# Opening loads as f32, two row tiles projected ahead, T4 loaded in three parts, and rows transposed by DMA

### Which function is being tuned?

```python
x = layernorm(x + attn(x))     # x [4, 4096, 1024] f32
x = layernorm(x + ffn(x))
# attn: q, k, v = x @ W_attn + b_attn; 16 heads of 64
#   w = softmax(q k^T / 8 / temperature + slope_h * (k - q), causal)
#   return (w v) @ W_proj + b_proj
# ffn (W ternary, s per output):
#   h = silu(x @ w1.T * s1) * (x @ w2.T * s2)     # 4096 wide
#   h = gelu(h @ h1.T * s)                        # 4096 x 4096
#   h = gelu(h @ h2.T * s)                        # 4096 x 4096
#   return h @ w3.T * s3
```

### What does the change do?

In the opening, the first two blocks of x (1 MB and 1 MB of bf16, here 2 MB and 2 MB of f32) and W_k are loaded as f32 from SyncE's queue into staging tiles, and VectorE casts them to bf16; before, GpSimd's queue cast them on the way. W_k comes in two halves of columns. TensorE takes both blocks against the first half, chunk by chunk, and then against the second; K of block 2 moves ahead of V of block 0. The identity and the masks are loaded later. The fill of ones in V_all comes after the casts.

For row tiles 1 and 2, the products of the projection over its first seven chunks (28 in all) are placed one by one in the last head's steps; the projection itself does only the last chunk of these tiles. The 16 turns on TensorE and ScalarE's copies of them are gone. Tiles 0 to 7 are transposed by DMA from x2bf in SBUF. The rows of the second pass are cast from f32 to bf16 in DRAM by one DMA at gate step 20 of the first pass, and transposed by one DMA where they were loaded before. The load of T4 is three loads of five chunks, each waited for where its first chunk is used.

```diff
-    return (k(0) + k(1) + v(0) + v(1) + k(2) + v(2) + k(3) + v(3) + q(0) + v(4) + q(1) + v(5)
+    return (k(0)[:4] + k(1)[:4] + k(0)[4:] + k(1)[4:] + k(2) + v(0) + v(1) + k(3) + v(2) + v(3)
+            + q(0) + v(4) + q(1) + v(5)
...
 NPT = 8
+AHEAD = 10
...
-    x2fm_scr = scratch("x2fm_scr", [8, 128, NT], BF16)
+    x2b_scr = scratch("x2b_scr", [NT // 2, C], BF16)
...
+    xs0 = at("xs0", 16 * KB, [128, 8, 512], F32)
+    xs1 = at("xs1", 32 * KB, [128, 8, 512], F32)
+    Wks = at("Wks", 48 * KB, [128, 8, C], F32)
...
-        for c in range(8):
-            e.wait_ge(wk_in[c], 32)
-            for oc in range(8):
-                mm = e.matmul(bank(oc), Wk[:, c, 128 * oc:128 * oc + 128], xb[0][:, c, :],
-                              start=(c == 0), stop=(c == 7))
+        def opening_groups(c, j, half):
+            for oc in range(4):
+                mm = e.matmul(bank(4 * j + oc), Wk[:, c, 512 * half + 128 * oc:
+                                                   512 * half + 128 * oc + 128],
+                              xb[j][:, c, :], start=(c == 0), stop=(c == 7))
                 if c == 7:
                     mm.then_inc(qkv_mm, 1)
-        for g in range(8, NEARLY):
+
+        for c in range(8):
+            for j in range(2):
+                e.wait_ge(first_ok, 3 * c + 2 + j)
+                opening_groups(c, j, 0)
+        for j in range(2):
+            for c in range(8):
+                if j == 0:
+                    e.wait_ge(first_ok, 24 + c + 1)
+                if c == 0:
+                    for oc in range(4):
+                        evicted(4 * j + oc)
+                        e.matmul(bank(4 * j + oc), Wk[:, 0, 512 + 128 * oc:640 + 128 * oc],
+                                 xb[j][:, 0, :], start=True, stop=False)
+                else:
+                    opening_groups(c, j, 1)
...
+
+        def ahead(k):
+
+            kc, t, nh = (k // 4, 1 + k // 2 % 2, k % 2)
+            if k == 0:
+                e.wait_ge(wp_in, 16)
+                e.wait_ge(yn_ok, 4 * 7)
+                e.wait_ge(p1_red, NP1 * H)
+                e.wait_ge(mrow_ok, H)
+            if kc == 4 and k % 4 == 0:
+                e.wait_ge(wp_in, 32)
+            e.matmul(bank(2 * (t - 1) + nh), y_sb[:, kc, 128 * t:128 * t + 128],
+                     Wp_sb[:, kc, 512 * nh:512 * nh + 512], start=(kc == 0), stop=False)
...
                 for i in range(BT[st], BT[st + 1]):
                     pv(h, i)
+                if h == H - 1 and 0 <= st - AHEAD < 28:
+                    ahead(st - AHEAD)
 
         def project(t, pairs):
+            if t in (1, 2):
+                pairs = (7,)
...
                     mm.then_inc(pj_mm, 1)
 
-        def turn(t):
-            e.wait_ge(x2bf_ok, t + 1)
-            if t >= 2:
-                e.wait_ge(fm_ok, t - 1)
-            b = 6 + t % 2
-            for c in range(8):
-                mm = e.transpose(psum_bf[0:128, 1024 * b + 128 * c:1024 * b + 128 * (c + 1)],
-                                 x2bf[t % 3][:, 128 * c:128 * c + 128], id_bf[:])
-            mm.then_inc(tr_mm, 1)
-
...
-            if t >= 7:
-                if t == 8:
-                    e.wait_ge(y_ev, 4 * H)
-                turn(t - 7)
             if t % 4 == 0:
                 e.wait_ge(yn_ok, 8 * 4 + t // 4 + 1)
             project(t, range(8))
...
+                if k == A22 and hr % 32 == 16 and c % 5 == 0 and c < 15:
+                    e.wait_ge(t4_ld[c // 5], 16 * (hr // 32 + 1))
...
-            if li == 1:
-                e.wait_ge(t_ld[T4], 16 * (p + 1))
...
-                e.wait_ge(fm_ok, 8)
+                for i in range(3):
+                    e.wait_ge(fm_in[i], 16 * len(range(i, 8, 3)))
...
-                    if p == 0 and idx == 0 and ts == 1:
-                        turn(9)
...
-        def turned(t):
-            e.wait_ge(tr_mm, t + 1)
-            src = psum_bf[0:128, 1024 * (6 + t % 2):1024 * (7 + t % 2)]
-            if t < 8:
-                dst = x2fm_p[:, :, 128 * t:128 * t + 128]
-            else:
-                dst = fm_q[(t - 8) // 4][:, :, 128 * (t % 4):128 * (t % 4) + 128]
-            e.copy(dst, src.rearrange("p (c m) -> p c m", m=128)).then_inc(fm_ok, 1)
...
+        for c in range(8):
+            e.wait_ge(wk_in[c], 48)
+            e.tensor_copy(xb[0][:, c, :], xs0[:, c, :]).then_inc(first_ok, 1)
+            e.tensor_copy(Wk[:, c, 0:512], Wks[:, c, 0:512]).then_inc(first_ok, 1)
+            e.tensor_copy(xb[1][:, c, :], xs1[:, c, :]).then_inc(first_ok, 1)
+        for c in range(8):
+            e.wait_ge(wk2_in[c], 16)
+            e.tensor_copy(Wk[:, c, 512:C], Wks[:, c, 512:C]).then_inc(first_ok, 1)
+        e.wait_ge(first_ok, 32)
+        e.memset(V_all[:, :, :, 64:96], 1.0).then_inc(dv, 1)
+        n.up()
...
-        for c in range(8):
-            e.dma_start(out=xb[0][:, c, :], in_=x_blk[0, c]).then_inc(wk_in[c], 16)
-            e.dma_start(out=Wk[:, c, :],
-                        in_=W_attn[128 * c:128 * c + 128, C:2 * C]).then_inc(wk_in[c], 16)
...
-        block(1)
+        e.wait_ge(srow_ok, 1)
+        e.dma_start(out=s_scr[:], in_=srow_t[:]).then_inc(srow_st, 16)
+        e.wait_ge(srow_st, 16)
+        e.dma_start(out=sbc[:], in_=s_scr[:]
+                    .rearrange("a (p b) -> (a p) b", p=128)).then_inc(sbc_in, 16)
+        e.wait_ge(wk2_in[1], 16)
+        block(2)
         weights(Wv, 2, wv_in)
-        block(2)
         block(3)
         weights(Wq, 0, wq_in)
...
             if t >= 3:
-                e.wait_ge(tr_mm, t - 2)
+                e.wait_ge(fm_in[t % 3], 16 * (t // 3))
...
         for t in range(16):
-            cast(t)
+            if t < 8:
+                cast(t)
+            else:
+                e.wait_ge(x2_ok, t + 1)
...
+                if p == 0 and idx == 20:
+                    for i in range(4):
+                        e.wait_ge(x2_st[i], 16 * 4)
+                    e.dma_start(out=x2b_scr[:], in_=x2_scr[1024:2048, :]).then_inc(x2b_st, 16)
...
-        e.dma_start(out=id_bf[:], in_=ident[:]).then_inc(const_in, 16)
-        e.dma_start(out=m1_sb[:], in_=mask1_in[:]).then_inc(const_in, 16)
-        e.dma_start(out=m2_sb[:], in_=mask2_in[:]).then_inc(const_in, 16)
...
+        for c in range(8):
+            rows = W_attn[128 * c:128 * c + 128, C:2 * C]
+            e.dma_start(out=xs0[:, c, :], in_=x_blk[0, c]).then_inc(wk_in[c], 16)
+            e.dma_start(out=Wks[:, c, 0:512], in_=rows[:, 0:512]).then_inc(wk_in[c], 16)
+            e.dma_start(out=xs1[:, c, :], in_=x_blk[1, c]).then_inc(wk_in[c], 16)
+        for c in range(8):
+            rows = W_attn[128 * c:128 * c + 128, C:2 * C]
+            e.dma_start(out=Wks[:, c, 512:C], in_=rows[:, 512:C]).then_inc(wk2_in[c], 16)
...
+        e.dma_start(out=id_bf[:], in_=ident[:]).then_inc(mask_in, 16)
+        e.dma_start(out=m1_sb[:], in_=mask1_in[:]).then_inc(mask_in, 16)
+        e.dma_start(out=m2_sb[:], in_=mask2_in[:]).then_inc(mask_in, 16)
...
-        for i in range(2):
-            e.wait_ge(fm_ok, 12 + 4 * i)
-            e.dma_start(out=x2fm_scr[:, :, 1024 + 512 * i:1536 + 512 * i].rearrange("c p m -> p c m"),
-                        in_=fm_q[i][:]).then_inc(fm_st, 16)
+            if 5 <= t < 13:
+                e.wait_ge(x2bf_ok, t - 4)
+                e.dma_start_transpose(out=x2fm_p[:, :, 128 * (t - 5):128 * (t - 4)],
+                                      in_=x2bf[(t - 5) % 3][:]).then_inc(fm_in[(t - 5) % 3], 16)
...
-            for k, prod in ((T2, S2), (T1, S1), (T3, S3), (T4, A22)):
+            for k, prod in ((T2, S2), (T1, S1), (T3, S3)):
                 e.wait_ge(pm, pm_prod(32 * p + 15, prod))
                 e.dma_start(out=Tb[:, k, 0:15, :], in_=T_scr[k]).then_inc(t_ld[k], 16)
+            e.wait_ge(pm, pm_prod(32 * p + 15, A22))
+            for i in range(3):
+                e.dma_start(out=Tb[:, T4, 5 * i:5 * i + 5, :],
+                            in_=T_scr[T4, :, 5 * i:5 * i + 5]).then_inc(t4_ld[i], 16)
...
                 e.wait_ge(pm, pm_prod(last, A22))
-                e.dma_start(out=x2fm_p[:], in_=x2fm_scr[:, :, 1024:2048]
-                            .rearrange("c p2 m -> p2 c m")).then_inc(x2fm_in, 16)
+                e.wait_ge(x2b_st, 16)
+                e.dma_start_transpose(out=x2fm_p[:], in_=x2b_scr[:]).then_inc(x2fm_in, 16)
```

More of the change, by code:

```diff
@@ L154 @@
 FIRST_LOADS = (5, 8, 11, 12, 13, 14)
-TURNS = {1: (10, 11), 3: (12, 13), 5: (14, 15)}
 XS_TILE = list(range(6, 16)) + list(range(6))
@@ L321, in _build @@
     sqd = [at(f"sqd{i}", (44 + 2 * i) * KB, [128, C], BF16) for i in range(2)]
-    fm_q = [at(f"fm_q{i}", (76, 88)[i] * KB, [128, 8, 512], BF16) for i in range(2)]
     lnst = at("lnst", 68 * KB, [128, 4, 36], F32)
@@ L348, in _build @@
     wk_in = [sem(f"wk_in{c}") for c in range(8)]
+    wk2_in = [sem(f"wk2_in{c}") for c in range(8)]
+    first_ok = sem("first_ok")
+    mask_in = sem("mask_in")
     wv_in = sem("wv_in")
@@ L394, in _build @@
     x2bf_ok = sem("x2bf_ok")
-    tr_mm = sem("tr_mm")
```

(62 more changed lines are left out.)

### What does the profiler show before the change?

The page is one execution under the profiler, slowest core; times in us unless marked ns, Lnnn a source line. Parts: engine busy times, 40 slices in busy tenths (PEclk is TensorE's granted clock), DMA queues, the critical chain, the costliest instruction groups (busy, mean ns, idle before and its releaser), DMA issues.

```text
span 3377.3 us, 49265 instructions; the slowest of 8 cores (3369.3 to 3377.3 us)
## 1 busy us (share of the span) xinstructions
PE 3306.1 (98%) x15952; PEld 1522.2 (45%) x15952; DVE 1660.5 (49%) x2431; ACT 1087.9 (32%) x1917; POOL 428.1 (13%) x674
## 2 busy tenths in 40 slices
PE   7999999999999999999999999999999999999998
PEld 3444444444444444444444444444444444444443
DVE  2217888888884544545443333135454444333313
ACT  1223778777777421111111111021211111111101
POOL 1000122221112311000000000111100000000010
PEclk9999999999999999999999999999999999999999
DMA  9542122211114854565675545946445557646492
GB/s 163 105 94 81 55 76 72 53 34 25 34 31 88 205 85 67 89 119 99 119 178 95 100 85 102 194 79 125 77 81 106 112 107 156 136 82 103 83 182 74
DMA packets 140799, 333.56 MB, mean 99 GB/s; under 512 B 14279, under 2 KB 68680, under 8 KB 136716
## 3 DMA queue, kind: packets, MB, share of 16 engines
q0 software_dynamic: 89120, 213.79, 39.2%
q1 hardware_dynamic: 51436, 116.62, 10.8%
HBM read 479.20 MB, written 56.62 MB: 159 GB/s over the span
## 4 chain that ended last, share of the span: by engine, by line
PE 93%; DMA 3%; DVE 2%; issue 1%; ACT 1%; POOL 0%; DVEq 0%; ACTq 0%; POOLq 0%; SPq 0%
PE ps L642 45%; PE ps L694 13%; PE ps L578 7%; PE ps L541 6%; PE ps L515 6%; PE ps L490 6%; PE ps L762 4%; DMA Tb<-T_scr 2%; PE ps L592 1%; DMA Wv<-W_attn 1%; PE ps L500 1%; DVE Mparts L1019 1%; PE ps L748 1%; ACT PT L809 1%; PE ps L769 1%
## 5 line engine op out<-in xcount | busy, mean ns | idle before, releaser
L642 PE MATMUL ps<-Tb,ring 128*128 128x512 bf16 x4096 | 908.1, 380 | 11.6 <-DMA Tb<-T_scr 11.6
L642 PEld LDWEIGHTS ps<-Tb,ring 128*128 128x128 bf16 x4096 | 401.4, 98 | 498.0 <-issue 17.6
L809 ACT ACTIVATE PT<-ps 128x512 bf16<-128x512 f32 (+1 forms) x1088 | 570.5, 584 | 138.9 <-PE ps L541 113.9
L1019 DVE TENSOR_REDUCE Mparts<-ps 128x1 f32<-128x1024 f32 x384 | 459.9, 1220 | 62.1 <-PE ps L578 55.0
L694 PE MATMUL ps<-x2fm_p,ring 128*128 128x512 bf16 x2048 | 443.0, 379 | 0.0
L541 PE MATMUL ps<-Qh,Kh 68*128 68x512 bf16 (+7 forms) x1280 | 342.9, 341 | 10.3 <-ACT PT L809 7.3
L642 PE MATMUL ps<-Ra,ring 128*128 128x512 bf16 x1536 | 341.6, 379 | 0.0
L642 PE MATMUL ps<-Rb,ring 128*128 128x512 bf16 x1536 | 341.6, 379 | 0.0
L578 PE MATMUL ps<-Kh,Qh 68*128 68x512 bf16 (+1 forms) x1152 | 334.7, 366 | 6.6 <-DVE Mparts L1019 6.0
L515 PE MATMUL ps<-PT,V_all 128*65 128x512 bf16 (+12 forms) x1280 | 321.9, 341 | 3.3 <-ACT yst L832 1.2
L1260 DVE TENSOR_TENSOR u_t<-ps,p_t 128x512 f32<-128x512 f32 x64 | 44.3, 692 | 565.4 <-ACT p_t L923 526.6
(11 more groups left out here) (159 smaller groups left out, 2707.5 us busy)
## 6 DMA issues: line engine op xcount, KB each, us to landing
ring<-h1q POOLq DMA_DIRECT2D x128, 512.0 KB, 7.3
ring<-h2q POOLq DMA_DIRECT2D x128, 512.0 KB, 6.6
ring<-w1q POOLq DMA_DIRECT2D x64, 256.0 KB, 4.6
ring<-w2q POOLq DMA_DIRECT2D x64, 256.0 KB, 5.5
ring<-w3T POOLq DMA_DIRECT2D x32, 512.0 KB, 15.7
T_scr<-tst SPq DMA_DIRECT2D x30, 512.0 KB, 9.0
Tb<-T_scr SPq DMA_DIRECT2D x8, 1920.0 KB, 22.1
K_scr<-kst SPq DMA_DIRECT2D x16, 512.0 KB, 3.6
```

The source lines that it names most:

```text
L642: mm = e.matmul(bank(b), w[:, c, :], xT[:, c, :], start=(first and c == 0), stop=(c == 15), skip_group_check=not first)
L809: e.activation(PT[ti % NPT][:, q0:512], bank(4 + ti % 3, off=q0, n=512 - q0), ACT.Exp).then_inc(pt_ok, 1)
L1019: e.reduce_max(Mparts[:, j, chn:chn + 1], bank(2 * (g % 2), n=width), axis=AX.X).then_inc(p1_red, 1)
```

### How long did it take before?

| quantity | value |
|---|---|
| time, median of 3 runs (lowest, highest) | 3573.57 us (3380.86, 3818.52) |
| time of the profiled execution | 3378.85 us |
| its span | 3377.3 us (cores 3369.3 to 3377.3) |
| granted clock, every core | 0.996 or 0.997 of full speed |
| TensorE busy | 3306.1 us, 98% |
| VectorE busy | 1660.5 us, 49% |
| ScalarE busy | 1087.9 us, 32% |
| GpSimd busy | 428.1 us, 13% |
| first product starts at | 9.78 us |
| load of T4 (1920 KB), first pass | 1746.74 to 1774.13 us |
| load of the second pass's rows (2048 KB) | 32.8 us from issue to landing |
| products of w3 ahead of the second pass | 2141.87 to 2252.37 us |

### What was expected?

TensorE was taken to bound the kernel nearly everywhere; 10 (opening) + 11 (turns) + 2 (projection ahead) + 4 (T4) = 27 us gained, less 5 us for the gated layer's start, gave 3357 us from 3378.9 us, range 3336 to 3388 us.

### Did it help?

New time over old: 1.0025, so close to no change.

The changed kernel is slower by a little: its ratio to the kernel before is 1.0025, with a 95% interval from 1.0015 to 1.0036, which is 8.5 us of 3381 us. The medians of all 11 runs of each are 3392.5 us against 3381.6 us; some executions of either kernel have one die at a lower clock and take over 1.5% longer, and the ratios leave them out. I had forecast 3357 us and a gain of 0.65%.

A forecast was written before the change was run, and what follows sets the result against it.

The forecast's parts named there:

- 4 us of gain: Waits for Tb at T4's load, 11.6 us over both passes: about 2 us a pass saved, 4 in all.
- only the last third now has to be there: At T4's load: the last part of one product needs only the last third, saving about 2 us a pass.
- 11 us gone from TensorE: Turns: 128 transposes, 9.4 us busy and 2.2 us of waits, leave TensorE's path if the DMA transposes keep up.
- 5 us back in a wait for tile 7: Start of the gated layer: 5 us lost waiting for tile 7's transpose, issued only after tile 8 is normed.
- keep up: Condition on the turns' 11 us gain: the DMA transposes must keep up.
- The strongest way to the other side: Slow DMA transposes, 6 us or more per tile, end some 25 us after the projection; with the 2 MB one, about 3395 us.
- a slow 2 MB transpose between the passes: Behind the w3 loads, it would add to the slow tile transposes' loss, to about 3395 us.
- Opening: Start of the kernel, waits for W_k and x: 10 us gained with VectorE's casts in the path.
- 12 of the 20 us of waits go: Opening: two blocks share each early chunk, giving TensorE 192 products where it had 128 before Wv must be there.
- Projection ahead: 28 products, 6 us, move into the last heads; half fits gaps, 3 us gained less 1 us: 2 us.
- tile 3's bank: Projection: 1 us lost because tile 3 comes upon its bank while VectorE is still busy with a reciprocal.

### Why was the prediction wrong?

**The main cause of the measured loss is T4 in three loads.** With this part alone the kernel before becomes 1.0015 times as long (1.0003 to 1.0028), and the stretches from the first seven-product group to w3 grow by 6.8 us in sum over the two passes; in the changed kernel they grow by 6.7 us of its 8.5 us. The prediction counted 4 us of gain, from "only the last third now has to be there" for the last part of one product. It took the last third to land when the one load had landed, and that is the step that failed. It landed later: with this part alone, 30.6 us after the first issue in place of 25.9 us, on average of eight cores and both passes; over two passes that is 9.4 us. With the three loads kept and waited for all at once, the same stretches grew by 11.6 us, so the waits by parts gave back 4.8 us, close to the forecast 4 us, out of a cost that the prediction did not have. The short stops also brought the clock down: five products that take 1.24 us at a granted clock of 1.00 took 2.29 us at 0.50 behind one of them. And the waits for these loads are not all named after them: with the weight sums that TensorE waits for at the same turns, the waits of these layers rose from 8.8 us before to 13.4 us in the changed kernel, and to as much with the three loads alone, on average of the cores; the prediction read 11.6 us for Tb, on one core.

Why three loads end later than one is only partly settled. With pieces of 5 KB per partition, the queue that loads T4 moved 4.8 MB in the first 24 us in place of 5.5 MB, and the weights' queue took more. But three loads cut by partitions, with rows of 15 KB as before, landed 29.7 us after the first issue while the weights' queue took less than before (1.1 MB in place of 1.2), and cost 9.5 us. So the delay goes with three loads in place of one, in both cuts tried; the mechanism inside was not found. The Trainium skill, "DMA: Bandwidth & Descriptors", section "Rules for kernel authors", says of two transfers to disjoint halves of the partitions that they use the same engines anyway, and advises one transfer of 128 partitions. The cut by partitions agrees with it, with the last part landing 3.8 us later than the one load.

**Transposes by DMA: wrong in two sizes.** The prediction had 11 us gone from TensorE and 5 us back in a wait for tile 7. Taken alone, the turns' removal shortened the projection by 6.0 us and the gated layer by 2.0 us, 8 us in all. The turns themselves cost about 10 us: the first pass's gated layer took 225.0 us with them, and the second pass's, which has none, 221.0 us. Of these 4.0 us only half came back, since the first pass's layer without turns took 223.0 us; at least a part of that is its first products, which run slower behind the new gap (in the changed kernel, at a granted clock of 0.93 over 20 us). The wait was 8.9 us alone and 11.7 us in the changed kernel (from a gap of 0.2 to 11.9 us), not 5. So this part cost 1 us alone and 3.6 us on top of the others (1102.4 us from the first row maximum to the first seven-product group, against 1098.8 us with the turns put back). The step that failed is that the transposes "keep up": each holds SyncE's queue for about 3 us and takes about 8 us to land, the last one up to 15 us, while the DMA engines' share in this stage rose from 0.68 to 0.92. Plain copies of the same tiles still left a gap of 6.4 us, and eight buffers in place of three changed nothing (11.9 us).

**The strongest way to the other side.** The prediction named slow transposes, which would end 25 us after the projection, and a slow 2 MB transpose between the passes, to about 3395 us in all. The first came in kind, with 11.7 us, less than half of the 25. The second did not count: that transpose did become slow, but the 110.5 us of w3 products hid it. Most of the measured loss is T4's, which this way does not have.

**Opening: 10 us forecast, about 1 us measured** (alone, 0.9995 of the time, 0.9984 to 1.0007, which is not clear of nothing; the first row maximum came 1 us earlier with it alone, and in the changed kernel no earlier than before). The failed step is that 12 of the 20 us of waits go because two blocks share each early chunk. The waits did not go: on the same core, 15.3 us for W_k and 5.6 us for x before, and 14.2, 4.6, 1.3 and 1.1 us after. Of the 20 us, 9.8 us lie ahead of the very first product, which more work per chunk cannot fill; that wait became 10.5 us. The prediction itself read a DMA share of 1.00 in this stage; with full engines, the other order of products here only moved the point at which TensorE ran out of data. V of block 0 started at 53.3 us before and at 68.7 us after, and the 64 products placed ahead of it are 64 x 0.216 = 13.8 us of that, so that the work up to there came 1.6 us later than in the old order on this core. Its weights, W_v, landed 53 us into the run before (10.9 + 42.1) and 68.5 us after (32.9 + 35.6). The profile counts 11.85 MB moved in the first 70 us before and 15.69 MB after, but that is no more work done: it lists a block of x at 1024 KB before, as bf16, and at 8 x 256 KB after, as f32, so the first two blocks and W_k are counted as 4 MB before and as 8 MB after, which is about the difference.

**Projection ahead: right.** The prediction had 6 us of products moved into the last heads, half of them into TensorE's gaps, less 1 us for tile 3's bank: 2 us net. Measured, with the turns on TensorE in both kernels, 4.9 us off the projection and 3.1 us onto the attention, 1.8 us net. About half of the 6 us went into TensorE's gaps, as forecast, and the wait for VectorE early in the projection is there, with 0.9 us.

In sum, the forecast of 27 us of gain less 5 us was in fact 0 to 1 us (opening) + 1.8 us (early products) gained, 3.6 us lost to the transposes and 6.7 us to T4: 7.5 to 8.5 us of loss in all, against 8.5 us by the ratio.

### What carries over to other kernels?

Before you split a load to shorten a wait while the DMA engines are full, compare the landing of the last part with that of the one load: the parts waited for early gained 4.8 us here, and the three loads cost 11.6 us. Where a DMA share of 1.00 stands beside waits for DMA, expect little of a new order of the work: it gained about 1 us here. Fewer bytes or an earlier start were not tried. Count a loader's cost by all waits of the stage, also those for other data that share the DMA engines. Before work goes from TensorE to a DMA queue, look at the share of that stage and at the issue time of the last piece, as only the last landing counts.

### What did the runs show of the hardware?

One DMA transpose of 2 MB took about twice as long as the plain load of as many bytes that it replaced, on all eight cores: 64.8 to 81.7 us to landing, against 31.9 to 34.8 us. The rows of core 0, before and then after, between the passes:

```profile
L1648 SPq DMA_DIRECT2D x2fm_p<-x2fm_scr x1: 403/403/403, 2139.9 to 2139.9; - x1
...
DMA to landing us min/median/max: 34.8/34.8/34.8
```

```profile
L1673 SPq DMA_TRANSPOSE x2fm_p<-x2b_scr x1: 60032/60032/60032, 2150.9 to 2150.9; - x1
...
DMA to landing us min/median/max: 73.3/73.3/73.3
```

It held SyncE's queue for 60 us, where the plain load held it for 0.4 us. What is issued behind a transpose waits that long: of the small ones, the one issued at 1118.18 us holds the queue for 3.65 us, and the next store goes out at 1121.92 us. The Trainium skill, "Advanced Engine Details and Errata", section "X-Bar Transpose (TRN2)", says that "TRN2 transpose DMAs are as fast as regular DMAs". Beside the ring's loads of this kernel this one was not, and the measurement decides.
